# A second block of spare rows for the padding of the expert tiles

### Which function is being tuned?

```python
x = x + layernorm(attn(layernorm(x), W_qkv, W_out))
x = x + layernorm(ffn(layernorm(x), router, gate_up, down, sh_gate, sh_up, sh_down, shared_gate))

# ffn, over all tokens t of width 512; E = 8 experts, TOP_K = 2, I_MOE = 352
shared = (silu(x @ sh_gate.T) * (x @ sh_up.T)) @ sh_down.T
top_v, top_i = top_k(softmax(x @ router.T), 2);  top_v = top_v / top_v.sum(-1)
combine = (one_hot(top_i, 8) * top_v[..., None]).sum(1)
for e in range(8):
    gate, up = split(x @ gate_up[e].T)
    out = out + (silu(gate) * up @ down[e].T) * combine[:, e:e + 1]
out = out + sigmoid(x @ shared_gate.T) * shared
```

### Which lines change?

There are 256 spare rows instead of 128. A list's unfilled entries name the first 128 in its even tiles and the other 128 in its odd tiles, both blocks are filled with zeros at the start, and the instruction that set the flag `new_expert` for every tile past the last list is taken out.

```diff
-PADS = P
+PADS = 2 * P
@@ pool_constants
-            nc.gpsimd.iota(unlisted[:, :, 0].rearrange("p (j r) -> p j r", r=P), pattern=[[0, LISTED // P], [1, P]],
+            nc.gpsimd.iota(unlisted[:, :, 0].rearrange("p (j r) -> p j r", r=P), pattern=[[P, LISTED // P], [1, P]],
                            base=TOKENS, channel_multiplier=0)
@@ pool_program
             for rows, zeros_of in ((xn2_rows, zero_rows.bitcast(F16)), (ffn_rows, zero_rows)):
-                pool.dma_start(rows[TOKENS:TOKENS + PADS], zeros_of).then_inc(s_zero, 16)
+                for o in range(TOKENS, TOKENS + PADS, P):
+                    pool.dma_start(rows[o:o + P], zeros_of).then_inc(s_zero, 16)
@@
                     if name == "out" and isinstance(n, int) and n == 0:
-                        pool.wait_ge(s_zero, 48)
+                        pool.wait_ge(s_zero, 80)
@@ complete
                 then(nc.vector.tensor_tensor(new_expert[:, 1:SLOT_TILES], kth_f[:, 1:SLOT_TILES], kth_f[:, 0:SLOT_TILES - 1],
                                              ALU.not_equal), s_plan)
-                then(nc.vector.scalar_tensor_tensor(new_expert[:, 3:SLOT_TILES], iota_t[:, 3:SLOT_TILES],
-                                                    ends[:, EXPERTS - 1:EXPERTS], new_expert[:, 3:SLOT_TILES], ALU.is_ge, ALU.max),
-                     s_plan)
                 nc.vector.memset(new_expert_i[:, 1:3], 16)
```

### What did one profiled run look like?

One profiled execution on the slowest core, in us unless ns is written; L12 is line 12 of the kernel. 1 busy time (PEld: TensorE's weight loads), 2 busy tenths in 40 slices (PEclk: granted clock), 3 DMA queues, 4 the chain that ended last, 5 costly groups with the idle time before them and its releaser, 6 DMA issues.

```text
span 1734.7 us, 32126 instructions
## 1 busy us (share of the span) xinstructions
PE 1530.9 (88%) x11161; PEld 997.5 (57%) x11162; DVE 1068.3 (62%) x1917; ACT 673.3 (39%) x1072; POOL 568.7 (33%) x531
## 2 busy tenths in 40 slices
PE   2523999999999999999999999979999999999950
PEld 1212667667566666666766765757566666666630
DVE  6767776775686586477586576665444544444337
ACT  3125533443433443353444343324334443333315
POOL 2232224224223232232331421430244334434327
PEclk9766999999999999999999999989999999999985
DMA  9002102202101201210300221143355556555685
GB/s 363 1 0 71 36 30 59 62 23 64 56 26 48 76 21 42 80 29 18 103 24 24 70 59 46 62 125 113 68 130 130 109 108 149 127 126 120 133 237 194
DMA packets 71296, 145.89 MB, mean 84 GB/s; under 512 B 17936, under 2 KB 17936, under 8 KB 69648
## 3 DMA queue, kind: packets, MB, share of 16 engines
q1 hardware_dynamic: 52416, 103.13, 18.2%
q0 software_dynamic: 18768, 41.24, 11.9%
HBM read 91.32 MB, written 53.02 MB: 83 GB/s over the span
## 4 chain that ended last, share of the span: by engine, by line
PE 71%; DVE 16%; issue 5%; DMA 4%; ACT 2%; POOL 1%; POOLq 0%; DVEq 0%; ACTq 0%; SPq 0%
PE bank L1059 16%; PE bank L1061 15%; PE bank L1060 15%; PE bank L1488 6%; PE bank L1490 6%; PE bank L1489 6%; DVE work L863 2%; DMA work<-xn_rows,tok 2%; DVE work L846 2%; PE bank L1068 2%; PE bank L1498 2%; DVE work L751 1%; DMA ffn_rows<-work,tok 1%; PE bank L1526 1%; DVE expert_w L769 1%
## 5 line engine op out<-in xcount | busy, mean ns | idle before, releaser
L1059 PE MATMUL bank<-work,expert_w 128*128 128x256 f16 (+1 forms) x1792 | 532.0, 297 | 35.1 <-ACT expert_w L657 18.8
L1060 PE MATMUL bank<-work,expert_w 128*128 128x256 f16 (+1 forms) x1792 | 532.1, 297 | 0.0
L1061 PE MATMUL bank<-work,expert_w 128*128 128x256 f16 (+1 forms) x1792 | 532.1, 297 | 0.0
L1488 PE MATMUL bank<-expert_w,work 128*128 (+1 forms) x781 | 258.5, 331 | 3.7 <-issue 2.5
L1490 PE MATMUL bank<-expert_w,work 128*128 (+1 forms) x781 | 258.1, 331 | 0.0
L1489 PE MATMUL bank<-expert_w,work 128*128 (+1 forms) x781 | 258.1, 330 | 0.0
L1059 PEld LDWEIGHTS bank<-work,expert_w 128*128 128x128 f16 x1792 | 176.0, 98 | 114.7 <-ACT expert_w L657 19.3
L1060 PEld LDWEIGHTS bank<-work,expert_w 128*128 128x128 f16 x1792 | 175.9, 98 | 76.9 <-issue 3.0
L1061 PEld LDWEIGHTS bank<-work,expert_w 128*128 128x128 f16 x1792 | 175.9, 98 | 62.8 <-issue 2.5
L1314 POOL DMA_INDIRECT ffn_rows<-work,tok x71 | 113.7, 1601 | 265.9 <-DVE work L1435 212.6
L697 ACT ACTIVATE expert_w<-bank,w_inv 128x256 f32<-128x256 f32 x176 | 82.3, 468 | 193.0 <-PE bank L1061 192.9
(11 more groups left out here) (201 smaller groups left out, 2410.2 us busy)
## 6 DMA issues: line engine op xcount, KB each, us to landing
expert_w<-w_gate_up_in SPq DMA_DIRECT2D x32, 352.0 KB, 3.1
work<-w_gate_up_in SPq DMA_DIRECT2D x8, 1408.0 KB, 6.7
work<-x_in SPq DMA_DIRECT2D x8, 1024.0 KB, 8.0
x_rows<-work SPq DMA_DIRECT2D x8, 1024.0 KB, 4.4
xn_rows<-work SPq DMA_DIRECT2D x8, 1024.0 KB, 4.4
ffn_rows<-expert_w SPq DMA_DIRECT2D x32, 256.0 KB, 2.1
expert_w<-ffn_rows SPq DMA_DIRECT2D x8, 1024.0 KB, 7.7
expert_w<-w_down_main_in SPq DMA_DIRECT2D x16, 256.0 KB, 2.6
```

What stands on the lines that cost most here:

```text
L1059: nc.tensor.matmul(bank, left[0], right[0], start=first, stop=False)
L1060: nc.tensor.matmul(bank, left[0], right[1], start=False, stop=False)
L1061: return nc.tensor.matmul(bank, left[1], right[0], start=False, stop=last)
L1488: nc.tensor.matmul(bank, left[0], right[0], start=first, stop=False)
```

### How long did it take before?

| what | us |
|---|---|
| median of 3 runs (1743.52 to 1746.6) | 1744.3 |
| the profiled execution's own time | 1736.47 |
| its span in the trace | 1734.7 |
| TensorE busy in the span | 1530.9 |
| VectorE busy | 1068.3 |
| ScalarE busy | 673.3 |
| GpSimd busy | 568.7 |

### Did it help?

Run time stayed within half a per cent, down by 0.36%.

The changed kernel takes 1738.16 us (median of 11 runs, 1732.46 to 1740.42), the kernel before in the same comparison 1743.52 us (11 runs, 1735.52 to 1748.87). The ratio is 0.9964 with a 95% interval of 0.9951 to 0.9978, which is 3.8 to 8.5 us less; the medians differ by 5.4 us.

A forecast was written before the change was run, and what follows sets the result against it. The prediction took the dummy tiles' scatter-adds, each waiting for the one before to land, to bound the end once TensorE is through. From 1744.3 us, 7.0 off and 0.5 on gave 1737.8 us, range 1734.5 to 1742.0.

The forecast's parts named there:

- The scatters: 7.0 us off: Last dummy tiles: without waits for the preceding landing, tile 70's scatter goes 6.5 to 7.5 us ahead of 1683.23.
- The 7.55 us behind the last scatter: GpSimd's stretch without a recorded wait behind tile 70's scatter; claimed to move along unshortened.
- the gaps near the start: Gaps of 6 to 7 us with no recorded wait on GpSimd's timeline, cited for the 7.55 us staying unshortened.
- The strongest way to no gain: DMA engines 0.98 busy until 1688: packed scatters land later, or the 7.55 us wait for traffic's end; about 1744 us.
- The two more fills: 0.5 us on: Two more GpSimd fills, 0.54 us each, precede 20 us of idle there; 0.5 us charged for their traffic.
- The sum: Whole kernel: 7.0 us off and 0.5 us on, from 1744.3, giving 1737.8 us.

### Why was the prediction nearly right, and which step missed?

The main cause of the measured outcome is that the scatters of the last three tiles, dummies, no longer wait for the landing of the one before; the last of them was issued 7.4 us sooner, and about 3 us of that went back into a longer gap behind it. The change took 5.4 us off by the medians of 1743.52 and 1738.16 us (ratio 0.9964, 0.9951 to 0.9978). With only the flag put back, and the 256 rows kept, the kernel took 1743.26 us against 1744.46 us for the kernel before (ratio 0.9993, 0.9981 to 1.0004): no gain clear of the noise was left.

- **The scatters: 7.0 us off. Right.** The prediction took the landing of the preceding tile out of each wait, kept the landing two tiles before, and had the last scatter 6.5 to 7.5 us earlier, set about equally by that landing and by the last down product. Counted from the scatter of tile 67, the last one moved from 23.33 to 15.95 us, so 7.4 us; against the 24.80 us of the trace with the flag put back it is 8.9. In the changed kernel the last down product and VectorE's result behind it end its wait (2.42 us of VectorE's idle time are for TensorE there), and no landing stands in the chain of waits any more. This end is steady: 15.9 to 16.3 us in five traces without the flag. With the flag it was 23.3, 24.8 and 28.2 us in three traces, since it adds up three landings under DMA traffic.
- **The 7.55 us behind the last scatter "should move along unshortened". This step missed.** The likeness to the gaps near the start was well seen: in front of all of them stands MODIFY_POOL_CONFIG, the mark of what is called GpSimd's code load here. One small GpSimd addition ahead of the expert tiles took the load out of the end and brought the changed kernel to 1727.93 us (0.9908 of the kernel before). But the load did not move unchanged; it grew to 10.73 us, and to 10.44 in a second trace. By starting sooner against the loads of the sums (SyncE's reads of the summed rows for the final stage) it lies inside them almost to its end: the DMA engines were 0.96 busy during it, where before they were 0.44 busy. With those loads held back it took 8.40 us. With VectorE idle beside it and the loads under way it took 9.49. About 3 of the 7.4 us went back this way.
- **The strongest way to no gain** was that the gap waits for the DMA traffic to end. Part of it happened: the gap is some 3 us longer in the traffic, and in the three traces with the loads of the sums beside it it ended within about a microsecond of the traffic's fall, so it may be held until then or only slowed; which, stays open. It is not that wait alone: with the sums held back 8.40 us remain, and in the kernel before the gap ended at 1692.49 us, over 2 us behind the last traffic.
- **The two more fills: 0.5 us on.** GpSimd's first arithmetic behind them came at 43.66 us instead of 43.10, so 0.56 us. That it reaches the end is not shown: with the fills and the 256 rows but the flag put back, the kernel's 1743.26 us are not above the 1744.46 us of the kernel before.
- **The sum.** 6.5 us were forecast; the medians give 5.4 and the interval of the ratio 3.8 to 8.5 us. By the trace from scatter 67 to the end it is 74.8 - 70.6 = 4.2 us, but the landings before vary: with the flag put back that stretch was 76.8 us, which would make it 6.2. That the forecast of 1737.8 us lies 0.4 us from the measured 1738.16 is in part luck: a loss of about 3 us is missing from it, and the scatters' gain, which varies by as much from trace to trace, can make that up.

The Trainium skill, GPSIMD Engine Reference, section 2.1 "Instruction dispatch", states that the first call to freshly loaded GpSimd code additionally pays about 6 us, seen behind MODIFY_POOL_CONFIG, with no instruction of its own in the profile. The gaps of this case agree in kind. In length, the way back to plain arithmetic took 6.7 to 7.2 us with DMA idle and up to 10.7 us beside the loads of the sums; here the measurement decides.

### What carries over to other kernels?

When a wait is taken out of an engine's last stretch, look at what that engine does next and what will run beside it then: a fixed cost that moves earlier can land in heavier traffic and give part of the gain back. Look up unexplained "issue" time by the line of the instruction behind it; a MODIFY_POOL_CONFIG there can be moved, with one small operation, to where GpSimd is not waited for, and in this kernel that was worth more than the change itself (10.2 us by the medians of 1738.16 and 1727.93 us, which come from two comparisons; 9.8 us by the ratios of 0.9964 and 0.9908). A chain of dependent scatters costs the sum of its landings, which here also varied, from 23.3 to 28.2 us over three traces.

### What did the runs show of the hardware that was not expected?

- GpSimd's code load took 6.7 to 7.2 us with DMA idle, 7.55 to 8.4 us beside light or ending traffic, and 9.5 to 10.7 us beside the loads of the sums at 283 to 319 GB/s; but only about 8.0 us at another place with 270 GB/s, where the traffic ceased at about 1157.5 us, 1.6 us ahead of the load's end. Whether traffic slows the load or holds it until the traffic ends stays open.
- A scatter-add of 128 rows of 2 KB took 5.6 to 9.9 us to land at the end of the kernel, longest for the first of the row, with the loads of the sums under way; between 1600 and 1640 us of the kernel before it took 4.9 to 5.0 us.
- Two executions of nearly the same program reach the same scatter 7.5 us apart (1659.90 and 1667.37 us, granted clock 0.957 and 0.950), more than the whole effect of the change, so spans of single traces cannot be set against each other here. In all, the three traces with the flag issue it at 1659.90 to 1664.57 us and the five without at 1664.13 to 1667.37; whether the change has a part in that was not tried.
